# Attention's numerators from fp32 to three rounded products, with q and kv in high and low parts

## What was changed

q of a tile is split into a high part, rounded by ScalarE, and a low part, the difference, by GpSimd; kv is split as it is copied out, both parts by VectorE, so that e_copied counts three to a batch. The numerators of a chunk are then three rounded products in place of one in fp32. The high part of q takes the room of the gated value's high part (the tile with i = 1 has room of its own). In VectorE's order the two side taps of the second convolution move up by one gelu's low part.

```diff
--- before.py
+++ after.py
@@ -83,6 +83,8 @@
 XN_BY_ACT = (2, 3, 4)
 
 FC2_AHEAD = 4
+
+COPIES = 3
 
 OFFSETS_AFTER = (3, 5)
 
@@ -227,7 +229,7 @@
     "d_kmin", "d_k", "e_kv", "d_qparts", "d_q", "e_masked", "e_rot", "e_copied",
 
     "xg_in", "xg_hi", "x_split", "gate_mm", "up_mm", "silu_d", "gated", "u_hi", "u_lo", "h1_mm", "h1_gelu",
-    "down_mm", "out_sum", "y_in", "b_products",
+    "down_mm", "out_sum", "y_in", "b_products", "q_split",
     "out_stored", "checked", "bits_max", "bits_sum", "flag_set",
 
     "prod", "x_f", "p1_kept", "u_sum", "c_gelu", "a_lo",
@@ -292,7 +294,7 @@
         wo_at = small_at[0]
         wo_hi, wo_lo = keep("wo_hi", [P, KC, C], F32R), keep("wo_lo", [P, KC, C], F32R)
         expand = keep("expand", [P, KC, P], F32R)
-        kve = keep("kve", [P, BATCHES, KC, P])
+        kve_hi, kve_lo = (keep(n, [P, BATCHES, KC, P], F32R) for n in ("kve_hi", "kve_lo"))
         kden = keep("kden", [P, BATCHES, KC, HQ])
         rs = {n: keep(f"rs_{n}", [P, 2, SUB]) for n in "abh"}
         nb = {n: keep(f"nb_{n}", [P, 2, SUB]) for n in "bh"}
@@ -353,6 +355,8 @@
         z = place("z", [P, KC, TOK], RA + 32864)
         conv = place("conv", [P, KC, TOK], RA + 36960)
         pe_hi, pe_lo = (place(n, [P, KC, TOK], RA + 41216 + 4096 * i, F32R) for i, n in enumerate(("pe_hi", "pe_lo")))
+        q_hi = [place(f"q{i}_hi", [P, KC, TOK], at_, F32R) for i, at_ in enumerate((RA + 41216, RD + 57600))]
+        q_lo = place("q_lo", [P, NT, KC, TOK], RA, F32R)
         z_parts = place("z_parts", [P, TOK], RA + 49408, F32R)
         zi_hi = place("zi_hi", [P, TOK], RD + 65792, F32R)
 
@@ -440,6 +444,8 @@
 
         late_in = s["stage_in"][1:3]
         s_kept, s_kept_before = (s["s_kept"], s["stage_in"][3]), (0, 16)
+
+        q_high, Q_HIGH_BEFORE = s["b_products"], 2
 
         X_BEFORE = KH * FRONTED
         H_BEFORE = 16 * (KH // HOUT) * FRONTED
@@ -1062,9 +1068,20 @@
                 pool.wait_ge(s["s_sum"], before + 3)
                 pool.tensor_tensor(a12, a12, a11, ALU.subtract).then_inc(s["s_sum"], 1)
 
+            def low_of_q(i):
+
+                pool.wait_ge(q_high, Q_HIGH_BEFORE + i + 1)
+                pool.tensor_tensor(q_lo[:, i % NT], qa[:, i % NT], q_hi[i == 1][:].bitcast(F32), ALU.subtract) \
+                    .then_inc(s["q_split"], 1)
+
             for i in E_STEPS:
                 if valid(i + 2):
                     halo(i + 2, x1, "g_x1", 1, "x1_halo")
+                if i == E_STEPS[0]:
+                    low_of_q(0)
+                    low_of_q(1)
+                if i > E_STEPS[1] and valid(i + 3):
+                    low_of_q(i + 3)
                 if i == 0:
                     pool.wait_ge(s["h1_mm"], KH * FRONTED)
                     pool.wait_ge(s["checked"], FIRST_CHECKS + 1)
@@ -1337,7 +1354,7 @@
 
             def high_of_z(b):
                 e.wait_ge(s["e_z"], b + 1)
-                e.wait_ge(s["e_copied"], 2 * BATCHES)
+                e.wait_ge(s["e_copied"], COPIES * BATCHES)
                 e.copy(zi_hi[:], zi[:]).then_inc(s["e_z_hi"], 1)
 
             def copy_z(i):
@@ -1396,16 +1413,33 @@
                     last = e.activation(out_, fc1_banks[m % 4], ACT.Gelu, bias=fb[:, m:m + 1])
                 last.then_inc(s["i_gelu"], 1)
 
+            def high_of_q(i):
+                e.wait_ge(s["e_den"], i // NT + 1)
+                e.wait_ge(s["q_in"], 16 * (i + 1))
+                if i == 1:
+                    for n in range(2):
+                        e.wait_ge(s["q_saved"][n], slot_count(TILES - 2 + n))
+                else:
+                    e.wait_ge(s["g_prod"], i)
+                e.copy(q_hi[i == 1][:], qa[:, i % NT]).then_inc(q_high, 1)
+
             lepe_centre(0)
             e.wait_ge(s["cst_in"], 64)
             e.copy(expand[:], expand_raw[:]).then_inc(s["w_set"], 1)
             for i in E_STEPS:
                 if (i + 3) % NT == 0 and valid(i + 3):
                     high_of_z((i + 3) // NT)
+                if i == E_STEPS[0]:
+                    high_of_q(0)
+                    high_of_q(1)
+                if i == E_STEPS[2]:
+                    high_of_q(i + 3)
                 front("e", i, "after_den")
                 if valid(i):
                     for m in range(KH - 1):
                         gelu(i, m)
+                        if m == 2 and valid(i + 3):
+                            high_of_q(i + 3)
                 if valid(i + 3):
                     copy_z(i + 3)
                 front("e", i, "after_z")
@@ -1708,7 +1742,11 @@
 
             def copy_rotated(b, n):
                 e.wait_ge(s["e_rot"], 2 * b + n + 1)
-                e.tensor_copy((kvr[:], kve[:, b])[n], rotated).then_inc(s["e_copied"], 1)
+                e.tensor_copy((kvr[:], kve_hi[:, b])[n], rotated).then_inc(s["e_copied"], 1)
+                if n == 1:
+                    e.wait_ge(s["e_copied"], COPIES * b + 2)
+                    e.tensor_tensor(kve_lo[:, b], rotated, kve_hi[:, b].bitcast(F32), ALU.subtract) \
+                        .then_inc(s["e_copied"], 1)
 
             def front(*where):
                 for n in FRONT.get(where, ()):
@@ -1962,16 +2000,16 @@
                     parts_of_z((i + 3) // NT)
                 front("e", i, "after_den")
                 if valid(i):
-                    for m in range(3):
+                    for m in range(2):
                         low_of_gelu(i, m)
                 if valid(i + 1):
                     conv3_side(i + 1, False)
                 if valid(i):
-                    low_of_gelu(i, 3)
+                    low_of_gelu(i, 2)
                 if valid(i + 1):
                     conv3_side(i + 1, True)
                 if valid(i):
-                    for m in range(4, KH - 2):
+                    for m in range(3, KH - 2):
                         low_of_gelu(i, m)
                 if valid(i + 3):
                     lepe_side(i + 3, False)
@@ -2313,7 +2351,7 @@
             def add_kv(i):
                 e.wait_ge(s["d_k"], i + 1)
                 e.wait_ge(s["d_vcopied"], i + 1)
-                e.wait_ge(s["e_copied"], 2 * (i // NT))
+                e.wait_ge(s["e_copied"], COPIES * (i // NT))
                 for n in range(SUB):
                     for k in range(KC):
                         last = e.matmul(kvp[:, k, :], kt[:, n, k * P:(k + 1) * P], vt[:, n, k, :],
@@ -2324,7 +2362,7 @@
             def rotate_kv(b, n):
                 e.wait_ge(s["cst_in"], 48)
                 e.wait_ge(s["e_masked"], b + 1)
-                e.wait_ge(s["e_copied"], 2 * b + n)
+                e.wait_ge(s["e_copied"], COPIES * b + n)
                 for k in range(KC):
                     last = e.matmul(rotated[:, k, :], rope[:, n, k, :], (kvs, kvr)[n][:, k, :], start=True, stop=True)
                 last.then_inc(s["e_rot"], 1)
@@ -2466,9 +2504,10 @@
 
             def numerators(i):
                 e.wait_ge(s["f_z"], i + 1)
-                e.wait_ge(s["q_in"], 16 * (i + 1))
+                e.wait_ge(s["q_split"], i + 1)
                 for k in range(KC):
-                    last = e.matmul(X[:, k, :], kve[:, i // NT, k, :], qa[:, i % NT, k, :], start=True, stop=True)
+                    last = split_product(e, X[:, k, :], lambda _: kve_hi[:, i // NT, k, :], lambda _: kve_lo[:, i // NT, k, :],
+                                         lambda _: q_hi[i == 1][:, k, :], lambda _: q_lo[:, i % NT, k, :], 1)
                 last.then_inc(s["f_num"], 1)
 
             def out_proj(i):
```

## The program it belongs to

```python
k_mean = kh.mean(axis=2, keepdims=True)
z = 1.0 / (jnp.einsum('bhnd,bhmd->bhnm', qh, k_mean) + 1e-06)
kv = jnp.einsum('bhnd,bhne->bhde', k_rope, vh) * (1.0 / n)
attn = jnp.einsum('bhnd,bhde->bhne', q_rope, kv) * z
...
attn = attn + _dwconv(v_bcl, lepe_w, lepe_b).transpose(0, 2, 1)
x = shortcut + attn * act_res @ out_w + out_b
x = x + _dwconv(x.transpose(0, 2, 1), cpe2_w, cpe2_b).transpose(0, 2, 1)
xn2 = _ln(x, norm2_g, norm2_b)
mlp = jax.nn.gelu(xn2 @ fc1_w + fc1_b, approximate=False) @ fc2_w + fc2_b
return x + mlp
```

## Baseline

| what | before |
|---|---|
| median of 3 runs | 1032.14 us (1031.96 to 1035.58) |
| the profiled execution | 1036.03 us, span 1034.2 us |
| TensorE busy (PE) | 995.3 us, 96% |
| VectorE busy (DVE) | 746.2 us, 72% |
| ScalarE busy (ACT) | 601.3 us, 58% |
| GpSimd busy (POOL) | 195.9 us, 19% |
| chain that ended last | PE 68%, DVE 8%, issue 4%, ACT 3% |

### One profiled run, no edit

One profiled execution on the slowest core, in us unless ns is written; L12 is line 12 of the kernel. 1 busy time (PEld: TensorE's weight loads), 2 busy tenths in 40 slices (PEclk: granted clock), 3 DMA queues, 4 the chain that ended last, 5 costly groups with the idle time before them and its releaser, 6 DMA issues.

```text
span 1034.2 us, 15908 instructions
## 1 busy us (share of the span) xinstructions
PE 995.3 (96%) x6020; PEld 868.3 (84%) x6020; DVE 746.2 (72%) x975; ACT 601.3 (58%) x875; POOL 195.9 (19%) x193
## 2 busy tenths in 40 slices
PE   3899999999999999999999999999999999999997
PEld 3778877788777787777788889989999999999997
DVE  6874689654647869988876586876888866886663
ACT  4788667667526365566555454555547654565434
POOL 3444256352603100000000131330300000000000
PEclk9999999999999999999999999999999999999999
DMA  8989715868696635534302773325593323322210
GB/s 307 417 249 357 245 50 184 302 201 250 211 343 205 209 135 206 184 102 163 123 21 82 262 267 102 103 82 184 182 368 144 125 84 119 103 100 85 82 42 22
DMA packets 63565, 180.99 MB, mean 175 GB/s; under 512 B 5072, under 2 KB 18384, under 8 KB 59856
## 3 DMA queue, kind: packets, MB, share of 16 engines
q1 hardware_dynamic: 63488, 179.95, 50.3%
HBM read 122.26 MB, written 66.06 MB: 182 GB/s over the span
## 4 chain that ended last, share of the span: by engine, by line
PE 68%; DVE 8%; issue 4%; ACT 3%; DMA 1%; POOL 1%; DVEq 0%; ACTq 0%
PE pr L2341 47%; PE pr L212 11%; PE pr L2519 6%; DVE x L1600 1%; PE pr L2471 1%; PE pr L205 1%; PE pr L2319 1%; DVE h_lo L1906 1%; PE pr L198 1%; DVE xp_lo L2057 0%; DVE conv L1600 0%; DMA h_s<-u 0%; PE pr L2464 0%; DMA h_s<-silu 0%; DVE tf L2041 0%
## 5 line engine op out<-in xcount | busy, mean ns | idle before, releaser
L2341 PE MATMUL pr<-xp_hi,wb 128*128 128x256 f32 x1344 | 315.6, 280 | 1.1 <-DVE u L2063 0.9
L2341 PE MATMUL pr<-xp_lo,wb 128*128 128x256 f32 x1344 | 314.9, 279 | 0.0
L2341 PEld LDWEIGHTS pr<-xp_hi,wb 128*128 128x128 f32 x1344 | 252.1, 188 | 3.5 <-issue 3.0
L2341 PEld LDWEIGHTS pr<-xp_lo,wb 128*128 128x128 f32 x1344 | 253.1, 188 | 0.6
L2341 PE MATMUL pr<-u_hi,ring 128*128 128x512 f32 x256 | 102.4, 400 | 1.8 <-POOL u_lo L989 1.0
L2341 PE MATMUL pr<-u_lo,ring 128*128 128x512 f32 x256 | 100.0, 391 | 0.0
L1456 ACT CAST xp_hi<-tf 128x1024 fp32r<-128x1024 f32 x48 | 50.3, 1047 | 41.2 <-DVE tf L2045 17.0
L2057 DVE TENSOR_TENSOR xp_lo<-tf,xp_hi 128x1024 fp32r<-128x1024 f32 x48 | 60.3, 1256 | 12.1 <-ACT xp_hi L1456 11.9
L1396 ACT ACTIVATE hf<-pr,fb 128x512 f32<-128x512 f32 x64 | 44.3, 692 | 30.0 <-PE pr L212 20.8
L2341 PEld LDWEIGHTS pr<-u_hi,ring 128*128 128x128 f32 x256 | 48.1, 188 | 14.3 <-issue 3.2
L2341 PEld LDWEIGHTS pr<-u_lo,ring 128*128 128x128 f32 x256 | 48.1, 188 | 10.5 <-issue 0.7
(11 more groups left out here) (231 smaller groups left out, 2337.8 us busy)
## 6 DMA issues: line engine op xcount, KB each, us to landing
ring<-w_s SPq DMA_DIRECT2D x42, 512.0 KB, 7.5
uf<-h_s SPq DMA_DIRECT2D x16, 1024.0 KB, 5.0
wb<-s_s SPq DMA_DIRECT2D x8, 1024.0 KB, 9.6
wb<-w_s SPq DMA_DIRECT2D x6, 1024.0 KB, 9.9
vw<-v_s SPq DMA_DIRECT2D x8, 514.0 KB, 6.5
xt<-x SPq DMA_DIRECT2D x8, 512.0 KB, 5.8
xn_s<-xh SPq DMA_DIRECT2D x8, 512.0 KB, 9.2
stage<-w_gated SPq DMA_DIRECT2D x2, 2048.0 KB, 12.8
```

The lines of the kernel that those rows point to most:

```text
L2341: return e.matmul(bank, w.bitcast(dt), v_.bitcast(dt), start=first, stop=last, skip_group_check=True)
```

## On the chip

Run time went up by 0.98%.

The changed kernel took 1043.76 us in the median of 5 runs (1042.01 to 1046.32), the kernel before 1034.92 us (1031.96 to 1036.29, 5 runs): a ratio of 1.0098, 95% interval [1.0082, 1.0114]. The medians differ by 8.8 us and the ratio stands for 10 us, so the change costs 9 to 10 us where a gain of 2 us was forecast. The profiled execution took 1042.01 us, with a span of 1039.9 us.

What follows compares the result with a forecast made beforehand. The prediction took TensorE to set the pace in attention's second half, VectorE's chain up to the pe_lo at 432.34. Its terms, -2.8 + 0.5 + 0.2 = -2.1 us, gave 1030.0 us, range 1028.4 to 1032.8.

Steps and rivals of the forecast that it cites:

- The numerators get 0.35 us shorter a tile: Attention's second half, TensorE: six rounded products take 1.37 us for 1.72 us, saving 0.35 us in each of 8 tiles, 2.8 us.
- The low part of kv adds 0.5 us before the denominators: Between rotation and denominators: one more VectorE operation of about 0.42 us where TensorE already waits, plus 0.5 us.
- ScalarE's extra cast is absorbed: Cast of some 1.0 us a tile after the third gelu: z's copy at about its old time, no new TensorE wait.
- the strongest way to a slower kernel: ScalarE's cast not absorbed, z's copy 1.0 us later: plus 3 to 6 us, 1033 to 1036 us; slower by over 0.5%: 0.06.
- What two tiles save where the chain is VectorE's: Up to the pe_lo at 432.34: VectorE may meet two tiles' saving of 0.7 us; a third taken as lost, plus 0.2 us.
- GpSimd's subtraction lies on an engine with room: One GpSimd subtraction of 128x1024 a tile, 2.39 us, on an engine with room; no cost in the sum.
- The side taps sooner take away the seventh gelu's wait: In the second half's gelus: with side taps sooner, the seventh gelu's 0.59 us wait for VectorE should go.

## Review

### Why the prediction was wrong

The main cause: GpSimd's subtraction of 128x1024 from SBUF, one for each tile, holds up VectorE. A VectorE operation with two operands in SBUF that meets it does nearly all of its work only after it has ended: a pair of taps took 3.55 us instead of 1.41 us. In the full steps of the second half (0 to 4, with both attention and MLP) the gelus wait for low parts that stand behind those taps, z's copy waits for the gelus, and the numerators on TensorE wait for z, 8.5 us in five tiles where it had been 0.3 us. With that subtraction replaced by a fill that reads nothing, and everything else of the change kept, the kernel took 1032.08 us, 0.998 [0.9971, 0.999] of before (the brackets are 95% intervals); with an addition of the same size by GpSimd in five tiles put alone into the kernel before, it took 1.0092 [1.0075, 1.0109] of before, against 1.0098 for the full change.

Point by point:

- **The numerators get 0.35 us shorter a tile, 2.8 us in all.** Right within 0.2 us: 1.39 us in place of 1.72 us where nothing waits, 0.33 us a tile, 2.6 us for eight.
- **The low part of kv adds 0.5 us before the denominators.** Right: TensorE's wait there grew from 0.61 to 1.06 us.
- **ScalarE's extra cast is absorbed and z's copy stays at its place.** Right for the cast: with a copy of 1.05 us by ScalarE put at its place in the kernel before, and nothing else, the kernel took 1.0006 [0.9996, 1.0015] of before. Wrong for z's copy, which came late behind the held taps, and TensorE did wait for it. The forecast named this cast as the strongest way to a slower kernel; it wasn't the way.
- **What two tiles save where the chain is VectorE's, 0.7 us, is lost by a third, 0.2 us.** Too little: with the fill in place of the subtraction, the stretch of steps 0 and 1 on TensorE (369.97 to 434.39) was 64.42 us against 64.23 us before (369.39 to 433.62), so all 0.7 us was lost there, by one profiled execution of each kernel.
- **GpSimd's subtraction lies on an engine with room, and costs nothing.** This step failed. GpSimd is busy for 19% in the kernel before, and nothing waits for its result (in one full step it was done at 481.15, z's copy at 486.38). But while it ran its 2.5 us VectorE's taps were held, 2.1 us for each of the eight: 17.1 of the 17.4 us by which VectorE's busy time grew. In steps 0 and 1, where VectorE's chain already set the pace, the low part of the gated attention (pe_lo), which ends that chain, came 5.2 us later; in steps 2 to 4 the numerators slipped by another 1.5 us a step, net of their own saving, to 9.7 us in the last tile.
- **The side taps sooner take away the seventh gelu's wait of 0.59 us.** True only while nothing holds the taps: with the fill in place of the subtraction that wait is gone, with the subtraction the sixth gelu waits 2.20 us. With the old order of VectorE and the rest of the change the time was 1.0099 [1.0082, 1.0116] of before; in either of the two orders a pair of taps meets the subtraction.

The sum had no term for GpSimd's subtraction, and that is its error: 11.7 us between the changed kernel and the one with the fill. The rest came out at -1.9 us [-3.0, -1.0] against the -2.1 us of the sum. That it is so close is in part luck, as the 0.2 us of VectorE's chain should have been 0.7 us, and the interval is wider than that. (The forecast of 1030.0 us started from 1032.14 us, the median of 3 runs of the kernel before; from the 1034.92 us of 5 runs the same sum gives 1032.8 us, still 11 us under the measured 1043.76 us.)

The trace of the kernel before already had the price. In its timeline, where GpSimd makes the low parts of the feed-forward units:

```profile
322.21 1.22 DVE L1875 TENSOR_TENSOR pe_lo<-acte,pe_hi 128x1024 fp32r<-128x1024 f32 x1
...
322.38 2.21 POOL L989 TENSOR_TENSOR u_lo<-full,u_hi 128x512 fp32r<-128x512 f32 x1 [1.32 <-DVE u_hi L1730]
...
323.35 0.74 DVE L1721 SCALAR_TENSOR_TENSOR full<-pr,prm,silu 128x512 f32<-128x512 f32 x1
...
324.95 1.31 POOL L989 TENSOR_TENSOR u_lo<-full,u_hi 128x512 fp32r<-128x512 f32 x1 [0.36 <-DVE u_hi L1730]
...
325.57 0.98 DVE L1730 CAST u_hi<-full 128x512 fp32r<-128x512 f32 x1
...
330.08 1.28 POOL L989 TENSOR_TENSOR u_lo<-full,u_hi 128x512 fp32r<-128x512 f32 x1 [0.36 <-DVE u_hi L1730]
...
331.33 0.43 DVE L1730 CAST u_hi<-full 128x512 fp32r<-128x512 f32 x1
...
331.68 2.45 DVE L1600 SCALAR_TENSOR_TENSOR conv<-vw,prm,conv 128x512 f32<-128x512 f32 x2
...
331.84 1.74 POOL L989 TENSOR_TENSOR u_lo<-full,u_hi 128x512 fp32r<-128x512 f32 x1 [0.48 <-DVE u_hi L1730]
```

GpSimd's subtraction of 128x512 took 1.28 us where VectorE held it up in nothing (at 330.08); behind VectorE's pe_lo, with two operands in SBUF, it took 2.21 us and ended 1.2 us after pe_lo did. At 331.84 it was VectorE that lost more: the taps took 2.45 us instead of 1.41 us. The operation at 323.35 has one of its two tiles in PSUM and kept its 0.74 us beside GpSimd. But two operands in SBUF are not needed: VectorE's cast from SBUF to SBUF, with one operand and 0.43 us long by itself (at 331.33), began at 325.57 within a subtraction of GpSimd, took 0.98 us and ended 0.3 us after it.

The Trainium skill, "SBUF — State Buffer", section "Who interferes with whom", says that GpSimd shares an SBUF port pair with VectorE, taken as a lock for the whole instruction, and that a VectorE instruction with two SBUF inputs contends with a GpSimd instruction that reads SBUF, not with one that only writes it. By that rule each subtraction would stop the taps for its length, and a fill would not; the runs agree on both, with 3.55 us against 1.41 us beside the subtraction and 1.41 us beside the fill.

### What to carry to other kernels

Before work is moved to an idle GpSimd, look at what VectorE does at that moment: if its operations read two tiles from SBUF, or are casts from SBUF to SBUF, and GpSimd's reads SBUF too, GpSimd's time is VectorE's time, and it is to be priced as if VectorE did the work. The same subtraction of 128x1024 takes VectorE 1.22 us (pe_lo) and GpSimd 2.5 us, so here the free engine charges VectorE 2.1 us for work that by this estimate it could do in 1.2 us (no run moved it there). Look in the trace for one form of instruction with two lengths (a median of 0.746 us and a highest of 1.79 us in attention's taps of before): what ran beside the long one shows the conflict before the change is made.

### What the runs showed of the hardware

- A VectorE operation that meets a running GpSimd operation that reads SBUF is not slowed evenly but does nearly all of its work after GpSimd's end: with GpSimd's addition alone put into the kernel before, a low part of 0.69 us began at 478.39, the addition ended at 480.22, and the low part ended 0.55 us later. It was so for three kinds of operation from SBUF to SBUF: taps (two tiles and a factor), plain subtraction, and a cast with one operand (0.98 us instead of 0.43 us, ending 0.3 us after GpSimd's subtraction). An operation with one of two tiles in PSUM kept its 0.74 us. GpSimd's recorded spans are rough.
- GpSimd filling 128x1024 with zeros takes 0.96 us and holds no tap up: their pair took 1.41 us with 0.75 us of it beside the fill. Subtracting over the same tile takes 2.5 us and costs a pair of taps 2.14 us.
- Three rounded products of 128x128 by 128x512 took TensorE 0.69 us (1.39 us for two chunks) where one in fp32 took 0.86 us, at a granted clock of 1.00 (2.4 GHz).
